# A macaron block on one core: the table of expert slots built on chip by products of one-hot rows and columns, in place of 256 indirect DMAs

## Chip, core and metric

The kernel runs on one core of one Trainium2 chip. The time is device microseconds of that core, from the start of the execution to its end. A run of the kernel before takes 3189.19 us as the median of three (3188.40 to 3189.47). The profile was taken in one execution of 3187.64 us, in which the core's span is 3186.0 us. Engines: TensorE (PE; PEld is its weight load), VectorE (DVE), ScalarE (ACT), GpSimd (POOL) and SyncE (SP), which only issues DMAs here.

## What is computed

A block of feed-forward, attention, feed-forward on 8192 tokens of 256 channels, in fp32:

```python
x = x + 0.5 * ffn(layernorm(x))          # routed to experts
x = x + attention(layernorm(x))          # linear attention, 4 sequences of 2048
x = x + 0.5 * ffn(layernorm(x))

def ffn(x):                              # T = 8192, 8 experts, top 2, cap = 2560 slots each
    logits = clip(x @ Wr); top_v, top_i = top_k(logits, 2)
    top_p = softmax over the two
    pos = rank of this (token, choice) among all earlier ones of the same expert
    kept = pos < cap
    xe[expert, pos] = x[token]           # set for what is kept
    ye = (silu(xe @ W1) * (xe @ W3)) @ W2
    out[token] += top_p * kept * ye[expert, pos]
```

## The kernel before

It has four phases, each a block in which every engine runs its own queue in the order written; a phase ends when all engines have ended theirs.

- **Routing phase** (`route_phase`): 64 chunks of 128 tokens in 8 groups of `NR` = 8 chunks, group g in buffer s = g % 2. Per group, VectorE normalises the rows (`Norm.run`: statistics, moments, then eight tensor_scalar, L161), TensorE transposes them through four PSUM banks (`transposes`, L233), ScalarE copies them to SBUF (`keep_xnT`, L240), TensorE makes the logits (`logits`, L249), VectorE chooses two experts (`choose`, L257 to L285), TensorE ranks the choices (`ranks`, L300 to L304), VectorE turns ranks into slots (`place`, L315 to L347). VectorE's order is: choose g, place g, normalise g+2. ScalarE's is: copy of the raw rows to x1, `keep_xnT` g, store of the normalised rows, exponent (`weigh`). At the end ScalarE and VectorE split the weights of expert 0 in a high and a low part (L648, L687), and SyncE loads those of expert 1 once that is done; it waits for them before the phase ends.
- **The slot table**: for each of 8 x 2560 slots a token number and half its weight, in a DRAM tensor of (20480, 2), filled with spare tokens at the start. `enter` (L349) issues on GpSimd one indirect DMA for each chunk and each of the two choices, 16 a group, 128 a phase; each scatters 128 entries. Slot n stands in row n % 128 and column n // 128 of a table of 128 x `SCOLS` = 160, which the expert phase loads into SBUF (L790).
- **Expert phase** (`expert_phase`, e1 and e2): tiles of 256 slots; GpSimd gathers the rows by the token numbers (L805), TensorE multiplies in three products of high and low parts in fp32r (`mm3`, L81 to L83), GpSimd adds the weighted rows to the accumulator with indirect DMAs (L813).
- **Middle phase** (`middle_phase`): attention on 64 chunks as a pipeline over steps n, and the routing of the second feed-forward in groups of 8 chunks beside it, one group behind: with g, c = divmod(n, 8), ranks and placing of group g-1 stand at c = 3. The table's scatters are issued by GpSimd behind each placing. The first matmuls of a step are L1103, then L1109, the scores L1119, attention L1127 and L1139.

The order of the routing phase around the change on ScalarE:

```python
def step(g, s, i):
    act.wait_ge(x_loaded[s], 16 * i + 16)
    act.dma_start(group(x1_g, g), xin[s][:]).then_inc(x_copied[s], 16)
    r.keep_xnT(act, g)
    act.dma_start(group(xn_g, g), xn[s][:]).then_inc(xn_stored[s], 16)
    r.weigh(act, g)
```

Of the kernel before, what the change touches and what calls it, by code (L numbers as in the profile page):

```python
# [18 lines left out]
F32 = mybir.dt.float32  # L19
# [29 lines left out]
NR = 8  # L49
GR = T // (NR * P)  # L50
# [4 lines left out]
DROPPED = 1.0e6  # L55
RSQRT_SEED = float(0x5F3759DF)
# [4 lines left out]
MGS = NCH // MG  # L61
PAIR = 2 * HD
# [104 lines left out]
class Router:  # L167
# [6 lines left out]
    def __init__(self, m, k, n, rank_bank, table, bufs, rank_at=0, turn_banks=None, lg_bank=None):  # L174
        self.k, self.n, self.table = k, n, table
# [22 lines left out]
        self.at = m.sb("r_at", [P, n, TOPK])  # L198
        self.entry = [m.sb(f"r_entry{b}", [P, n, TOPK, 2]) for b in range(bufs)]
        self.entry_at = [m.sb(f"r_entry_at{b}", [P, n, TOPK], I32) for b in range(bufs)]  # L200
        self.bufs = bufs
# [11 lines left out]
        self.entry_ready = m.sem("r_entry_ready")  # L213
        self.entered = [m.sem(f"r_entered{b}") for b in range(bufs)]
        self.seen_ready = m.sem("r_seen_ready")
        self.count_made = m.sem("r_count_made")

# [89 lines left out]
    def place(self, dve, g, b, entered):  # L307
        self.place_first(dve, g)
        self.place_rest(dve, g, b, entered)
# [18 lines left out]
    def place_rest(self, dve, g, b, entered):  # L328


        n, entry, entry_at = self.n, self.entry[b], self.entry_at[b]
# [10 lines left out]
        token = self.k.token[:].rearrange("p (g c) -> p g c", c=n)  # L342
        token = token[:, g] if isinstance(g, int) else token[:, bass.ds(g, 1)].rearrange("p o c -> p (o c)")
        dve.tensor_copy(entry[:, :, :, 0].bitcast(I32), token.unsqueeze(2).broadcast_to([P, n, TOPK]))
        dve.tensor_scalar(entry[:, :, :, 1], self.prob[:], 0.5, None, ALU.mult)
# [3 lines left out]
    def enter(self, pool, g, b):  # L349
        wait_alone(pool, self.entry_ready, g + 1, self.k.passed)  # L350
        for c in range(self.n):
            for j in range(TOPK):
                pool.indirect_dma_start(
                    self.table, bass.IndirectOffsetOnAxis(ap=self.entry_at[b][:, c, j:j + 1], axis=0),
                    self.entry[b][:, c, j, :], None,
                    bounds_check=SLOTS - 1, oob_is_err=False).then_inc(self.entered[b], 16)
# [6 lines left out]
    def tiles(self, dve, ntile, first_tile):  # L363
# [3 lines left out]
        dve.tensor_scalar(cnt, self.rank_bank[:, self.RANK_AT:self.RANK_AT + E], float(CAP), float(TS - 1), ALU.min, ALU.add)  # L367
# [15 lines left out]
class Setup:  # L383


    def __init__(self, m, k, inputs, bank_b, bank_m):
# [11 lines left out]
        self.masks0, self.masks = m.sem("su_masks0"), m.sem("su_masks")  # L398
        self.means_made, self.centered = m.sem("su_means_made"), m.sem("su_centered")
# [24 lines left out]
    def make_masks(self, pool):  # L424
# [10 lines left out]
        pool.iota(k.spare[:], pattern=[[P, TS // P]], base=T, channel_multiplier=1)  # L435
        pool.memset(k.ones[:], 1.0).then_inc(masks0, 1)
# [20 lines left out]
    def numbers(self, dve):  # L457
        k = self.k
        dve.wait_ge(self.masks0, 1)
        dve.tensor_copy(k.expert[:], k.expert_i[:])  # L460
        dve.tensor_copy(k.region[:], k.region_i[:])

        dve.tensor_scalar(k.parity_i[:], k.parity_i[:], HD, None, ALU.bitwise_and)
        dve.drain()
        dve.tensor_scalar(k.odd[:], k.parity_i[:, 0:1], 0.5, None, ALU.is_gt)
        dve.tensor_scalar(k.even[:], k.parity_i[:, 0:1], 0.5, None, ALU.is_lt)

# [97 lines left out]
def route_phase(nc, k, attention, x_in, xn_out, x1_out, out, tables, w, slot_a, raw, raw_loaded, tiles_out):  # L565
# [4 lines left out]
    with ExitStack() as ctx:  # L570
# [4 lines left out]
        unfilled = m.sb("unfilled", [P, SCOLS, 2])  # L575
        turn_banks = [m.ps(f"turn{i}") for i in range(4)]
        r = Router(m, k, NR, m.ps("rank"), tables[0], 2, turn_banks=turn_banks, lg_bank=m.ps("lg"))
        norm = Norm(m, "n", NR)
# [5 lines left out]
        w_low = m.sem("w_low")  # L584
        blank = m.sem("blank")
# [15 lines left out]
        with nc.Block() as block:  # L601
# [25 lines left out]
            def _(act):  # L627
                act.wait_ge(blank, 1)
                for i in range(2):
                    act.dma_start(tables[i].rearrange("(p n) c -> p (n c)", p=P),  # L630
                                  unfilled[:].rearrange("p n c -> p (n c)")).then_inc(cleared, 16)
# [4 lines left out]
                def step(g, s, i):  # L636
# [5 lines left out]
                    if isinstance(g, int) and g == 1:  # L642
                        su.keep_heads(act)

                rounds(act, step)
# [3 lines left out]
                act.wait_ge(cleared, 16 * 5)  # L649
# [756 lines left out]
```

## Time and profile before

| | us |
|---|---|
| median of three runs | 3189.19 |
| profiled execution | 3187.64 |
| its span | 3186.0 |
| TensorE busy | 2938.3 (92%) |
| VectorE busy | 1413.9 (44%) |
| ScalarE busy | 1201.6 (38%) |
| GpSimd busy | 1174.9 (37%) |

The page of the profile cuts the span in 40 slices of 79.65 us; each digit is the busy share of a slice in tenths, PEclk the granted clock of TensorE in tenths of full speed:

```profile
PE   4429999999999999998999993999999999999998
DVE  7623434343434343434777772434434343434343
POOL 4753333333333333330113215333343434343433
PEclk7559999999999999998999996999999999999999
```

The first three slices, in which TensorE is busy 4, 4 and 2 tenths, are the routing phase and the change to the first expert phase. The middle phase lies in the slices from the 19th, where VectorE is busy 7 tenths, to the 24th; the slice behind them, with TensorE at 3, holds the change to the second expert phase. A busy TensorE is not one at its peak: matmuls are pipelined, and their ends are modelled.

### The profile page before, as it was taken

The numbers are of one execution on the slowest core, as the hardware profiler recorded it, in microseconds if no ns is written. First come the engines' busy times: TensorE is split into PE (matmuls) and PEld (weight loads), VectorE is DVE, ScalarE is ACT, GpSimd is POOL, SyncE is SP. The second block draws the span as 40 slices with busy tenths as digits, with TensorE's granted clock in tenths as the row PEclk, the third lists the DMA queues.
The fourth block names the chain that finished last, engine by engine and source line by source line (L and its number), as shares of the span: only waits on it lengthen the run. The fifth ranks groups of instructions, "written<-read, shape, count | busy, mean of one in ns | idle before, by whom it ended". The sixth has DMA issues, their size and how long they took to land. (4 is left out here: it accounts for less than half of the span.)

```text
span 3186.0 us, 68238 instructions
## 1 busy us (share of the span) xinstructions
PE 2938.3 (92%) x25886; PEld 2843.1 (89%) x25887; DVE 1413.9 (44%) x3386; ACT 1201.6 (38%) x2383; POOL 1174.9 (37%) x1520
## 2 busy tenths in 40 slices
PE   4429999999999999998999993999999999999998
PEld 4429999999999999996888882999999999999998
DVE  7623434343434343434777772434434343434343
ACT  1213434343434343433444441434434343434343
POOL 4753333333333333330113215333343434343433
PEclk7559999999999999998999996999999999999999
DMA  8423131322313131111211103313132213222211
GB/s 263 126 56 68 31 68 31 68 55 45 69 28 71 29 69 28 31 30 41 68 41 55 55 28 92 70 27 73 26 72 59 39 26 72 66 33 66 33 26 30
DMA packets 153037, 180.48 MB, mean 57 GB/s; under 512 B 22065, under 2 KB 126769, under 8 KB 152945
## 3 DMA queue, kind: packets, MB, share of 16 engines
q0 software_dynamic: 61376, 72.67, 14.1%
q1 hardware_dynamic: 73824, 88.72, 9.0%
q10 hardware_dynamic: 17744, 17.89, 1.7%
q8 instruction: 55, 0.90, 0.1%
q14 instruction: 38, 0.30, 0.0%
HBM read 107.84 MB, written 71.37 MB: 56 GB/s over the span
## 5 line engine op out<-in xcount | busy, mean ns | idle before, releaser
L975 DVE TENSOR_TENSOR e_hid<-e_ps,e_gate 128x512 f32<-128x512 f32 x540 | 373.0, 691 | 1047.7 <-ACT e_gate L935 1047.7
L81 PE MATMUL e_ps<-e_xT_hi,c_wa_hi 128*128 128x256 f32 x2144 | 608.5, 284 | 3.9 <-DVE e_xT_lo L969 3.0
L81 PE MATMUL e_ps<-e_xT_hi,e_wb_hi 128*128 128x256 f32 x2176 | 609.4, 280 | 0.0
L82 PE MATMUL e_ps<-e_xT_lo,e_wb_hi 128*128 128x256 f32 x2176 | 609.0, 280 | 0.0
L83 PE MATMUL e_ps<-e_xT_hi,e_wb_lo 128*128 128x256 f32 x2176 | 608.9, 280 | 0.0
L82 PE MATMUL e_ps<-e_xT_lo,c_wa_hi 128*128 128x256 f32 x2144 | 607.6, 283 | 0.0
L83 PE MATMUL e_ps<-e_xT_hi,c_wa_lo 128*128 128x256 f32 x2144 | 603.6, 282 | 0.0
L979 DVE TENSOR_TENSOR e_h_lo<-e_hid,e_h_hi 128x512 fp32r<-128x512 f32 x540 | 373.9, 692 | 376.9 <-ACT e_h_hi L937 376.9
L935 ACT ACTIVATE e_gate<-e_ps 128x512 f32<-128x512 f32 x540 | 322.1, 596 | 545.5 <-PE e_ps L83 544.8
L937 ACT ACTIVATE e_h_hi<-e_hid 128x512 fp32r<-128x512 f32 x540 | 341.4, 632 | 420.7 <-DVE e_hid L975 420.7
L813 POOL DMA_INDIRECT x<-e_yrow,e_y_token x140 | 225.5, 1611 | 655.9 <-ACT e_yrow L948 632.8
L813 POOL DMA_INDIRECT out<-e_yrow,e_y_token x138 | 222.4, 1611 | 650.8 <-ACT e_yrow L948 348.9
L81 PEld LDWEIGHTS e_ps<-e_xT_hi,c_wa_hi 128*128 128x128 f32 x2144 | 404.1, 188 | 5.9 <-issue 5.9
L82 PEld LDWEIGHTS e_ps<-e_xT_lo,e_wb_hi 128*128 128x128 f32 x2176 | 409.3, 188 | 0.0
L83 PEld LDWEIGHTS e_ps<-e_xT_hi,e_wb_lo 128*128 128x128 f32 x2176 | 409.2, 188 | 0.0
L81 PEld LDWEIGHTS e_ps<-e_xT_hi,e_wb_hi 128*128 128x128 f32 x2176 | 409.2, 188 | 0.0
L83 PEld LDWEIGHTS e_ps<-e_xT_hi,c_wa_lo 128*128 128x128 f32 x2144 | 408.6, 191 | 0.0
L82 PEld LDWEIGHTS e_ps<-e_xT_lo,c_wa_hi 128*128 128x128 f32 x2144 | 404.7, 189 | 0.0
L805 POOL DMA_INDIRECT e_xrow<-normed_rows,e_token x274 | 332.4, 1213 | 176.9 <-POOL e_token L834 118.7
L81 PE MATMUL e_psy<-e_wb_hi,e_h_hi 128*128 128x256 f32 x1088 | 313.1, 288 | 0.0
L83 PE MATMUL e_psy<-e_wb_hi,e_h_lo 128*128 128x256 f32 x1088 | 307.3, 282 | 0.0
L81 PE MATMUL e_psy<-c_wa_hi,e_h_hi 128*128 128x256 f32 x1072 | 306.2, 286 | 0.0
(232 smaller groups left out, 5204.4 us busy)
## 6 DMA issues: line engine op xcount, KB each, us to landing
raw<-w SPq DMA_DIRECT2D x204, 256.0 KB
r_xin<-x SPq DMA_DIRECT2D x8, 1024.0 KB, 6.9
x<-r_xin ACTq DMA_DIRECT2D x8, 1024.0 KB, 4.6
normed_rows<-r_xn ACTq DMA_DIRECT2D x8, 1024.0 KB, 6.6
mi_x<-x SPq DMA_DIRECT2D x8, 1024.0 KB, 8.1
out<-mi_x SPq DMA_DIRECT2D x8, 1024.0 KB, 5.2
normed_rows<-mi_xn SPq DMA_DIRECT2D x8, 1024.0 KB
e_xrow<-normed_rows,e_token POOLq DMA_INDIRECT x274, 3.0
```

Source lines behind the costliest of these rows:

```text
L81: pe.matmul(out, a[0], b[0], start=first, stop=False)
L82: pe.matmul(out, a[0], b[1], start=False, stop=False)
L83: return pe.matmul(out, a[1], b[0], start=False, stop=last)
L805: pool.indirect_dma_start(xrow[:, sub, :], None, xn, bass.IndirectOffsetOnAxis(ap=token[:, sub:sub + 1], axis=0), bounds_check=ROWS - 1, o ...
L813: pool.indirect_dma_start(acc, bass.IndirectOffsetOnAxis(ap=y_token[:, sub:sub + 1], axis=0), yrow[:, sub, :], None, bounds_check=ROWS - 1 ...
L935: act.activation(gate[:, j % 2, :], ps1[j % 2][:], ACT.Silu).then_inc(gated, 1)
L937: act.activation(h[0][:, j * 512:(j + 1) * 512], hid[:, j % 2, :], ACT.Copy).then_inc(h_high, 1)
L975: dve.tensor_tensor(hid[:, j % 2, :], ps3[j % 2][:], gate[:, j % 2, :], ALU.mult).then_inc(hid_ready, 1)
L979: dve.tensor_tensor(h[1][:, at], hid[:, j % 2, :], h[0][:, at].bitcast(F32), ALU.subtract).then_inc(h_ready, 1)
```

## The change

The DRAM tables, their filling, the scatters and the load of the entries go. The table is now a sum of matrix products. For each chunk and each of the two choices there is a one-hot matrix of rows (128 tokens x 128, `picked_row`) and one of columns scaled by three values (128 tokens x 3 x 160, `picked_col`: the token's mark, the high and the low part of its weight). `tabulate` multiplies the first by the second, 16 fp32r products of 480 columns a group, added up in a PSUM bank: over all groups in the routing phase, and over one group at a time in the middle phase, where VectorE adds it to an SBUF tile (`keep_table`). `read_table` turns the sums into token numbers and weights.

The one-hot matrices are made by GpSimd for chunks 0 to 4 of a group of the routing phase (`pick`, 4 operations a pair of chunk and choice) and by VectorE (`pick_rows`, 2 operations a pair) with ScalarE (`spread`, 3 a pair) for chunks 5 to 7. In the middle phase GpSimd makes all of them, except in the last group, where it makes those of chunks 0 to 3 and VectorE and ScalarE the others. `tabulate` of group g-1 stands behind the ranks of group g in the routing phase, and at c = 6 between scores and attention in the middle phase. There is one set of one-hot matrices, so the picks of a group wait for the table of the one before. In the routing phase the eight scalings of the normalisation move from VectorE to ScalarE, behind the rest of its step, and the banks for the transposes are three.

```diff
-        dve.scalar_tensor_tensor(self.at[:], self.row[:], float(SCOLS), self.col[:], ALU.mult, ALU.add)
-        wait(dve, self.entered[b], entered)
...
-        dve.tensor_tensor(entry_at[:], self.at[:], self.drop[:], ALU.add).then_inc(self.entry_ready, 1)
...
+        dve.tensor_scalar(self.half[:], self.prob[:], 0.5, None, ALU.mult)
+        dve.drain()
+        dve.tensor_copy(self.rowf[b][:], self.row[:])
+        dve.tensor_tensor(self.colf[b][:], self.col[:], self.drop[:], ALU.add)
+        dve.tensor_copy(self.high[b][:], self.half[:])
+        dve.drain()
+        dve.tensor_tensor(self.low[b][:], self.half[:], self.high[b][:].bitcast(F32),
+                          ALU.subtract).then_inc(self.placed, 1)
...
+    def pick(self, pool, g, b, chunks):
+
+        k = self.k
+        pool.wait_ge(self.placed, g + 1)
+        wait(pool, self.tabled, g)
+        for c in chunks:
             for j in range(TOPK):
-                pool.indirect_dma_start(
...
+                pool.tensor_scalar(self.picked_row[:, c, j, :], k.steps[:, 0:P], self.rowf[b][:, c, j:j + 1], None,
+                                   ALU.is_equal)
+                for v, scalar in enumerate(self.scalars(g, b, c, j)):
+                    ins = pool.tensor_scalar(self.picked_col[:, c, j, v, :], k.steps[:], self.colf[b][:, c, j:j + 1],
+                                             scalar, ALU.is_equal, ALU.mult)
+        ins.then_inc(self.picked, 1)
+
+    def pick_rows(self, dve, g, b):
+
+        k = self.k
+        dve.drain()
+        wait(dve, self.tabled, g)
+        for i, c in enumerate(self.shared):
+            for j in range(TOPK):
+                dve.tensor_scalar(self.at_col[:, i, j, :], k.steps[:], self.colf[b][:, c, j:j + 1], None, ALU.is_equal)
+                ins = dve.tensor_scalar(self.picked_row[:, c, j, :], k.steps[:, 0:P], self.rowf[b][:, c, j:j + 1], None,
+                                        ALU.is_equal)
+            ins.then_inc(self.col_ready, 1)
+
+    def spread(self, act, g, b, ready):
+        act.wait_ge(self.placed, g + 1)
+        for i, c in enumerate(self.shared):
+            act.wait_ge(self.col_ready, ready + i + 1)
+            for j in range(TOPK):
+                for v, scalar in enumerate(self.scalars(g, b, c, j)):
+                    ins = act.activation(self.picked_col[:, c, j, v, :], self.at_col[:, i, j, :], ACT.Copy, scale=scalar)
+            ins.then_inc(self.spread_ready, 1)
+
+    def tabulate(self, pe, g, first, last, shared=None):
+
+        n, out = self.n, self.table_bank[:, 0:VALUES * SCOLS]
+        pe.wait_ge(self.picked, g + 1)
+        if shared is not None:
+            pe.wait_ge(self.spread_ready, shared)
+        for c in range(n):
+            for j in range(TOPK):
+                ins = pe.matmul(out, self.picked_row[:, c, j, :], self.picked_col[:, c, j].rearrange("p v s -> p (v s)"),
+                                start=(first and c == 0 and j == 0), stop=(last and c == n - 1 and j == TOPK - 1))
+        ins.then_inc(self.tabled, 1)
...
-        turn_banks = [m.ps(f"turn{i}") for i in range(4)]
...
+        turn_banks = [m.ps(f"turn{i}") for i in range(3)]
...
-                def step(g, s, i):
+                def ln(g, s, i):
+                    act.wait_ge(n_ready, g + 1)
+                    wait(act, xn_stored[s], 16 * i)
+                    norm[s].scaled(act, lambda c: xin[s][:, c, :], xn[s], r.xn_ready)
+
+                def step(g, s, i, last=False):
                     act.wait_ge(x_loaded[s], 16 * i + 16)
...
                     r.keep_xnT(act, g)
...
+                    r.spread(act, g, s, len(SHARED) * g)
+                    if not last:
+                        ln(g + 2, s, i + 1)
...
                 def ln(g, s, i):
                     dve.wait_ge(x_loaded[s], 16 * (i + 1))
-                    wait(dve, xn_stored[s], 16 * i)
-                    norm.run(dve, lambda c: xin[s][:, c, :], xn[s], r.xn_ready)
+                    for c in range(NR):
+                        norm[s].statistics(dve, xin[s][:, c, :], c)
+                    norm[s].moments(dve, n_ready)
...
                     r.choose(dve, g)
-                    r.place(dve, g, s, 16 * NR * TOPK * i)
+                    r.place(dve, g, s)
+                    r.pick_rows(dve, g, s)
...
                     wait(pe, r.rank_read, g)
                     r.ranks(pe, g)
+                    if not (isinstance(g, int) and g == 0):
+                        table(g - 1)
...
+                    if c == TAB and g >= 1:
+                        wait(pe, v_kept, min(n + 3, NCH))
+                        if g == MGS:
+                            pe.wait_ge(r.count_read, 1)
+                        r.tabulate(pe, g - 1, True, True, len(LAST_SHARED) if g == MGS else None)
```

`ALONE` is range(0, 5), `SHARED` range(5, 8), `LAST_ALONE` range(0, 4), `LAST_SHARED` range(4, 8), `VALUES` 3, `TAB` 6.

## Rows read from the trace of the kernel before

**Rows 1.** Windows: busy us (x) of PE, PEld, DVE, ACT, POOL; clock, DMA, GB/s.

```profile
33.00:204.00 171.00, 62.41 (x418) 60.65 (x416) 95.16 (x550) 24.19 (x40) 130.60 (x128) 0.56 0.48 148
...
1480.00:1932.00 452.00, 445.81 (x5145) 370.54 (x5141) 324.71 (x1160) 206.91 (x601) 109.64 (x112) 1.00 0.15 46
```

**Rows 2.** Timeline, VectorE, routing phase (start us, us, line, tiles, count).

```profile
22.07 2.67 DVE L161 TENSOR_SCALAR r_xn<-r_xin,r_n_mv,r_n_rstd 128x256 f32<-128x256 f32 x8
...
91.12 0.21 DVE L257 TENSOR_SCALAR r_r_lg<-r_lg 128x64 f32<-128x64 f32 x1
...
94.08 0.23 DVE L285 TENSOR_TENSOR r_r_chosen<-r_r_oh 128x64 bf16<-128x64 f32 x1
...
98.14 2.71 DVE L133 BATCH_NORM_STATS2 r_n_stats<-r_xin 128x6 f32<-128x256 f32 x8
...
104.83 2.74 DVE L161 TENSOR_SCALAR r_xn<-r_xin,r_n_mv,r_n_rstd 128x256 f32<-128x256 f32 x8
...
157.79 6.58 DVE L687 TENSOR_TENSOR c_wa_lo<-raw,c_wa_hi 128x6144 fp32r<-128x6144 f32 x1
```

**Rows 3.** Timeline, GpSimd, end of the routing phase and start of the experts.

```profile
157.79 0.98 POOL L353 DMA_INDIRECT table<-r_r_entry,r_r_entry_at  x1 [0.30 <-issue]
159.07 6.16 POOL L353 DMA_INDIRECT table<-r_r_entry,r_r_entry_at  x1 [0.30 <-issue]
...
206.82 0.52 POOL L844 MEMSET e_yrow<- 128x512 f32 x1 [3.01 <-POOLq L601]
```

**Rows 4.** Timeline, SyncE's queue, end of the routing phase.

```profile
164.40 15.27 SPq L553 DMA_DIRECT2D raw<-w  x12
```

**Rows 5.** Timeline, TensorE, routing phase and start of the experts.

```profile
28.68 0.24 PE L300 MATMUL r_rank<-r_r_chosen,c_before 128*128 128x64 bf16 x1 [7.17 <-DVE r_r_chosen L285]
...
79.21 3.67 PE L233 MATMUL r_turn<-c_ident,r_xn 128*128 128x128 f32 x16
82.67 3.92 PE L249 MATMUL r_lg<-c_wr,r_r_xnT 128*128 128x8 f32 x32
...
217.79 1.12 PE L874 MATMUL e_psx<-c_ident,e_xrow 128*128 128x128 f32 x4 [68.65 <-DMA e_xrow<-normed_rows,e_token]
```

**Rows 6.** Timeline, ScalarE, routing phase and end of the middle phase.

```profile
80.36 0.60 ACT L240 ACTIVATE r_r_xnT<-r_turn 128x512 f32<-128x512 f32 x1 [3.53 <-PE r_turn L233]
...
1939.20 3.04 ACT L1235 ACTIVATE mi_xn<-mi_x,mi_n_shift,mi_n_rstd 128x256 f32<-128x256 f32 x6
```

**Rows 7.** Groups by line, middle phase (busy us, mean ns | idle before).

```profile
L1208 ACT ACTIVATE mi_qeo<-mi_qk,c_even 128x256 f32<-128x256 f32 x49 | 23.3, 476 | 0.0
```

**Rows 8.** Timeline, TensorE, start of the second expert phase.

```profile
1984.83 0.58 PE L81 MATMUL e_ps<-e_xT_hi,c_wa_hi 128*128 128x256 f32 x1 [1.50 <-DVE e_xT_lo L969]
...
1986.27 0.41 PE L81 MATMUL e_ps<-e_xT_hi,c_wa_hi 128*128 128x256 f32 x1
...
1987.95 0.28 PE L83 MATMUL e_ps<-e_xT_hi,c_wa_lo 128*128 128x256 f32 x1
1988.07 0.28 PE L81 MATMUL e_ps<-e_xT_hi,c_wa_hi 128*128 128x256 f32 x1
```

**Rows 9.** DMA issues to 230 us: queue, count, KB each, us to landing.

```profile
r_xin<-x SPq DMA_DIRECT2D x8, 1024.0 KB, 6.9
```

**Rows 10.** Timeline, TensorE, middle phase, chunk 6 of a group.

```profile
1569.44 0.71 PE L1127 MATMUL mi_yo<-mi_qT,mi_state 128*128 128x128 f32 x4
```

**Rows 11.** Timeline, VectorE, middle phase: placing of two groups.

```profile
1552.40 0.17 DVE L347 TENSOR_TENSOR mi_r_entry_at<-mi_r_at,mi_r_drop 128x16 int32<-128x16 f32 x1
...
1944.43 0.18 DVE L347 TENSOR_TENSOR mi_r_entry_at<-mi_r_at,mi_r_drop 128x16 int32<-128x16 f32 x1
```

**Rows 12.** Timeline, GpSimd, start: selects on 128 and on 8 elements.

```profile
2.94 0.29 POOL L445 TENSOR_SCALAR_AFFINE_SELECT c_causal<-c_causal 128x128 f32<-128x128 f32 x1
3.19 0.19 POOL L448 TENSOR_SCALAR_AFFINE_SELECT c_heads<-c_heads 128x8 f32<-128x8 f32 x1
```

**Rows 13.** Timeline, GpSimd, start of the second expert phase.

```profile
1970.65 0.53 POOL L844 MEMSET e_yrow<- 128x512 f32 x1 [3.02 <-POOLq L1059]
```

More of the change, by code:

```diff
@@ L49 @@
 NR = 8
+ALONE, SHARED = range(0, 5), range(5, NR)
 GR = T // (NR * P)
@@ L55 @@
 DROPPED = 1.0e6
+MIDDLE = T // 2
+VALUES = 3
 RSQRT_SEED = float(0x5F3759DF)
@@ L61 @@
 MGS = NCH // MG
+COUNT, TAB = 4, 6
+LAST_ALONE, LAST_SHARED = range(0, 4), range(4, MG)
 PAIR = 2 * HD
@@ L197, in __init__ @@
         self.drop = m.sb("r_drop", [P, n, TOPK])
[L198 to L201, printed above, removed]
+        self.rowf = [m.sb(f"r_rowf{b}", [P, n, TOPK]) for b in range(2)]
+        self.colf = [m.sb(f"r_colf{b}", [P, n, TOPK]) for b in range(2)]
+        self.half = m.sb("r_half", [P, n, TOPK])
+        self.high = [m.sb(f"r_high{b}", [P, n, TOPK], F32R) for b in range(2)]
+        self.low = [m.sb(f"r_low{b}", [P, n, TOPK]) for b in range(2)]
+        self.picked_row = m.sb("r_picked_row", [P, n, TOPK, P], F32R)
+        self.picked_col = m.sb("r_picked_col", [P, n, TOPK, VALUES, SCOLS], F32R)
+        self.at_col = at_col
+        self.unfilled = m.sb("r_unfilled", [P, SCOLS])
+        self.upper = m.sb("r_upper", [P, SCOLS])
+        self.tokenf = m.sb("r_tokenf", [P, SCOLS])
         self.more = m.sb("r_more", [P, E])
@@ L212, in __init__ @@
         self.rank_read = m.sem("r_rank_read")
-        self.entry_ready = m.sem("r_entry_ready")
-        self.entered = [m.sem(f"r_entered{b}") for b in range(bufs)]
+        self.placed = m.sem("r_placed")
+        self.picked = m.sem("r_picked")
+        self.col_ready = m.sem("r_col_ready")
+        self.spread_ready = m.sem("r_spread_ready")
+        self.tabled = m.sem("r_tabled")
         self.seen_ready = m.sem("r_seen_ready")
         self.count_made = m.sem("r_count_made")
+        self.count_read = m.sem("r_count_read")
     def start(self, dve):
@@ L562, in wait_raw, with route_phase @@
         eng.wait_ge(raw_loaded[q % 2], 16 * (PIECES // 2 * n + q // 2 + 1))
-def route_phase(nc, k, attention, x_in, xn_out, x1_out, out, tables, w, slot_a, raw, raw_loaded, tiles_out):
+def route_phase(nc, k, attention, x_in, xn_out, x1_out, out, entries, w, slot_a, raw, raw_loaded, tiles_out):
     ntile, first_tile = tiles_out
@@ L643, in step @@
                         su.keep_heads(act)
-                rounds(act, step)
+                    r.spread(act, g, s, len(SHARED) * g)
+                    if not last:
+                        ln(g + 2, s, i + 1)
+                ln(0, 0, 0)
+                ln(1, 1, 0)
+                step(0, 0, 0)
+                step(1, 1, 0)
+                with act.Fori(1, GR // 2 - 1) as i:
+                    for s in range(2):
+                        step(2 * i + s, s, i)
+                step(GR - 2, 0, GR // 2 - 1, last=True)
+                step(GR - 1, 1, GR // 2 - 1, last=True)
                 su.keep_fold(act)
@@ L692, in _, with table @@
                 su.make_masks(pool)
-                pool.wait_ge(cleared, 16 * 5)
-                rounds(pool, lambda g, s, i: r.enter(pool, g, s))
-                for s in range(2):
-                    pool.wait_ge(r.entered[s], 16 * NR * TOPK * (GR // 2))
+                pool.wait_ge(su.marks, 1)
+                for g in range(GR):
+                    r.pick(pool, g, g % 2, ALONE)
             @block.tensor
             def _(pe):
+                def table(g):
+                    known = isinstance(g, int)
+                    r.tabulate(pe, g, known and g == 0, known and g == GR - 1, len(SHARED) * (g + 1))
                 def step(g, s, i):
@@ L1082, in _ @@
                 for g in range(MGS):
-                    r.enter(pool, g, g % 2)
-                for b in range(2):
-                    pool.wait_ge(r.entered[b], 16 * MG * TOPK * (MGS // 2))
+                    r.pick(pool, g, g % 2, range(MG) if g < MGS - 1 else LAST_ALONE)
             @block.tensor
@@ L1244, in _ @@
                         r.weigh(act, g - 1)
+                    if c == 4 and g == MGS:
+                        r.spread(act, MGS - 1, (MGS - 1) % 2, 0)
                     if chunk(n + 2):
@@ L1315, in _ @@
                         mask(n + 1)
+                    if n == NCH + COUNT:
+                        r.tiles(dve, ntile, first_tile)
+                    if c == TAB and g >= 1:
+                        keep_table(g - 1)
                     if chunk(n):
@@ L1363, in macaron @@
     x1 = nc.dram_tensor("x1", (ROWS, D), F32).ap()
-    tables = [nc.dram_tensor(f"table{i}", (SLOTS, 2), F32).ap() for i in range(2)]
     weights = (w1, w3, w2)
```

126 lines of the change are left out of this document (76 added, 50 removed).

## Prediction, written before the changed kernel ran

> **What bounds the kernel now.** I read first busy time by stretch, then the timeline of each engine in one group of rows, then the places where one phase hands over to the next. Two stages matter. In the routing phase no compute engine is full: between 33 and 204 us TensorE is busy 62 us, VectorE 95, GpSimd 131 [rows 1]. GpSimd issues 128 scatters at 1.28 us each (0.98 busy, 0.30 issue; the pattern repeats without a gap), so 20.5 us for a group of eight chunks, and it is what ends the phase [rows 3]. VectorE needs about 16 us a group (from the choice at 91.12 to the next at 107.5, where L161's eight end) [rows 2]. In the middle phase TensorE is busy 446 of 452 us at a granted clock of 1.00 [rows 1], and GpSimd's scatters are hidden, except the last sixteen. The two expert phases do not change.
>
> **Routing phase: the new ring.** The scatters go, and with them GpSimd's 20.5 us a group. What replaces them runs round four engines, and the order of ScalarE's queue closes a ring. ScalarE's step g now ends with the normalisation of group g+2 (`ln`), which waits for VectorE's moments, and only behind it stand the copy of the residual and `keep_xnT` of group g+1; TensorE's logits of g+1 wait for `keep_xnT`, and VectorE's next choice waits for the logits. Before, `xn` came from VectorE itself and `keep_xnT` ran while VectorE was busy. From "chosen" of group g (the end of L285) to that of g+1:
> - ranks 0.6 with the hop, 0.9 until TensorE is free; then `tabulate(g-1)`, 16 matmuls of 480 columns in fp32r. An fp32r matmul of 256 columns starts every 0.21 us at the half clock, every 0.12 at the full one, and the clock rose 3.1 us after the dense stream began (1984.83 to 1987.95) [rows 8]. By columns 480 take 0.40 or 0.21 us. The granted clock of this phase is 0.56 on the mean [rows 1] and the table follows an idle stretch, so 8 at 0.40 and 8 at 0.21: 4.9 us (bounds 3.4 and 6.4). Together 5.8; this covers placing (3.8 us from chosen to 98.14 [rows 2]), whose operations are as many as before.
> - `pick_rows` waits for that table: 12 VectorE operations. Nearest row: the tensor_scalar with two per-partition scalars, 8 of 256 elements in 2.67 us [rows 2], 0.335 us each, of which 0.27 is one element per 1.04 ns. So 160 elements take 0.24, 128 take 0.20: 2.65 us (bounds 1.8, if they ran at twice that rate, and 5.3, see rival C). 8.5 us.
> - statistics and moments of g+2: 98.14 to 104.83, and 0.2 for the shift [rows 2]: 6.9. 15.4 us.
> - `ln` on ScalarE: eight of the middle phase's form (Identity, two per-partition operands, 256 columns), six in 3.04, so 0.49 each [rows 6]: 4.0, with the hop 4.1. `spread` lies before it, 18 operations of 160 columns; L1208's 0.48 us for 256 [rows 7] less 0.08 for 96 columns fewer (at VectorE's and GpSimd's 0.8 to 1.0 ns) and 0.1 of overlap is 0.29 each, 5.2 us, beginning at the first `col_ready`; it ends at 12, under the moments. 19.5 us.
> - issue of a DMA 0.4, first `keep_xnT` 0.60 [rows 6], the fourth pair's transposes, which now wait for a bank (three instead of four), 0.9, then the logits, 3.9 [rows 5]: 25.3 us.
> - choosing, 91.12 to 94.31 [rows 2]: 3.2. 28.5, and 0.5 for hops: **29 us**.
>
> GpSimd's own part (ten pairs) is 11 to 16 us and starts at 5.9, so it is hidden. The load of x(g+2) now waits for a copy that ScalarE issues 9 us before "chosen": at the load's 6.9 us [rows 9] for each of the two, of 1 MB, it lands at 5, needed at 8.5: hidden.
>
> Start: moments of groups 0 and 1 end at 13.5 and 20.4 us, ScalarE normalises until 24.5, then 5.8 to the logits and 3.2 to the choice: chosen(0) at 33.7, where ranks(0) started at 28.68 before [rows 5]. Group 1 has no table in front: 27. Then five rings of 29: chosen(6) at 205.7. Behind group 6 there is no `ln`: `spread` ends at 12, plus 5.8 and 3.2: chosen(7) at 227.
>
> **The end of the routing phase.** Two chains start there. The table: `tabulate(6)` to 5.9, GpSimd's pick 11, `tabulate(7)` 4.9, reading 2: 24. The weights: ScalarE's `spread` to 12, fold and `slot_a` 6, VectorE's L687 6.6 [rows 2]: 24.7, and only then SyncE loads expert 1, which it also waits for in this phase: its queue issues for 15.3 us from 164.40 on [rows 4], and I take 18 with the landing. That was hidden under the scatters; now it is the last: phase end at 227 + 43 = 270. From the next phase's first GpSimd operation (206.82) to its first TensorE operation (217.79) are 11.0 us [rows 3, 5]; with 1.2 for the change of block the experts start at 282 instead of 218: **+64 us**.
>
> **Middle phase.** On TensorE's path lie seven `tabulate` of 16 matmuls at the full clock, 0.213 each: 3.4 us, **+24**. VectorE's `keep_table` runs beside attention. GpSimd has 64 operations between placing (1552.57, the end of L347 [rows 11]) and the place of `tabulate`, behind the scores of chunk 6 (1569.44 [rows 10]): 16.9 us. No row shows a GpSimd tensor_scalar. The nearest, the affine select on 128 elements, has a spacing of 0.25 us and takes 0.29, against 0.19 on 8 [rows 12], so 0.83 ns an element: a pair (128 and three of 160) costs 1.06, sixteen 17.0, with the start 17.3. Late by 0.4: **+3** for seven. I take this end because the select is also a compare and a choice over one input; the other end, if the second arithmetic step costs as much again per element, is 1.5 a pair.
> The last group: placed at 1944.6 [rows 11], GpSimd's eight pairs to +8.8, sixteen products 4.9, keep and read 3.3, block end 1.2: the next block starts at 1962.8 instead of 1970.65 [rows 13]: **-8**.
>
> Sum: 64 + 24 + 3 - 8 = 83 us on the profiled execution's 3187.64 (its span 3186.0 and 1.6 around it): 3271. The median of the runs is 1.5 higher: **3272 us**.
>
> **A rule against the change.** The select's 0.83 ns an element says that GpSimd keeps pace with VectorE's 1.04 [rows 12, 2]. The Trainium skill, "GPSIMD Engine Reference", section 4.1, would leave elementwise work to VectorE, GpSimd being about twice as slow with two inputs and roughly at line rate with one. By its factor of two a pair would cost 1.84 us (an estimate from that page and VectorE's row) and the total would be about 3365; the row and the page's own exception for one input speak for the cheap end.
>
> **Rivals.**
> - B, GpSimd late in the middle: at 1.5 us a pair sixteen take 24.3 us with the start, 7.4 past the place of `tabulate`, seven times 52, less the 3 already counted, and 3.5 in the tail: 3325 us. For it: two steps and two per-partition scalars, of which the select has none. Against: the slope.
> - C, `pick_rows` and GpSimd's picks block each other, twice the 2.65 us in each ring: +18, 3290 us. For it: one scatter took 6.16 us while VectorE's L687 ran [rows 3, 2]. Against: L161's eight took 2.74 us with scatters beside them and 2.67 before the first scatter [rows 2]. The Trainium skill, "SBUF — State Buffer", section "Who interferes with whom", names this lock for a VectorE operation with two SBUF inputs or in a two-port mode; L687 has two inputs and agrees. That L161's form is outside those modes is my reading of its rate.
> - D, the other side: ScalarE's handover does not close the ring (`ln` and `keep_xnT` are covered), and a group goes at VectorE's pace, 15.7 us as now. Then chosen(7) comes at 28.6 + 7 x 15.9 = 140, the experts start at 195 instead of 218, -23, and with +24 and -8 (the +3 not needed) the total is 3182. Faster than before needs a ring under 16 us; ScalarE's 4.1 and the 5.8 behind it stand in the way, since VectorE has nothing to do there.
> - E, the table is not built as said, or an unseen cost (a slower fp32r product at 480 columns: by the 264-column fp32 rows at most double) adds 24 or more: over 3296.
>
> **Chances.** Forecast 0.63 (own range 3248 to 3298), B 0.16, C 0.08, D and what lies near it 0.07, E 0.06. Range: at the low end fast tables (-10), fast `pick_rows` (-6) and a ring shorter by 2 us (-12): 3243; at the high end B, and a little: 3335. A measurement tells 0.2%, 6.4 us, from no change: faster 0.05, the same 0.03, slower 0.92.
>
> **What would show it.** Right: "chosen" every 29 us in the routing phase; VectorE idle 9 to 10 us before each clipping of the logits; ScalarE waiting for the moments; SyncE's weight loads last before the expert phase; TensorE in the middle phase with 3.4 us more per eight chunks and waits under 1 us for the picks. Wrong: a ring of 16 to 20 us, or TensorE waiting several us in front of each table. The forecast falls with the ring: each us of it is 6 us of the total.

## The result, and the profile after

| | before | after |
|---|---|---|
| median | 3188.89 us | 3637.13 us |
| lowest to highest | 3187.42 to 3191.08 | 3636.41 to 3639.13 |
| ratio | | 1.1406, 95% interval 1.1393 to 1.1418 |
| span of the profiled execution | 3186.0 | 3636.5 |

The change makes the kernel 14% slower, 448 us. The forecast was 3272 us with a range to 3335: slower was right, the size was not. Experts do not change, so the rows at which they begin and end split the loss (first and last transposes of gathered rows by TensorE, L874 before and L971 after; the first transposes of the middle phase, L1094 before and L1193 after; "lost" is what each stretch adds to the one before it):

| | before | after | lost | forecast |
|---|---|---|---|---|
| first expert phase starts | 217.8 | 369.1 | 151.3 | 64 |
| middle phase starts | 1444.9 | 1598.1 | 1.9 | 0 |
| second expert phase starts | 1982.2 | 2432.8 | 297.4 | 19 |
| its last tile | 3168.1 | 3618.6 | -0.1 | 0 |

The page of the changed kernel, in 40 slices of 90.9 us:

```profile
PE   3442999999999999979665666539999999999998
POOL 5888333333333333312445555543333333333333
PEclk7555999999999999989878787869999999999999
```

TensorE, which was full in the middle phase before [rows 1], is now at 5 to 6 tenths in the slices from the 20th to the 26th, and its granted clock falls with it; GpSimd is at 8 tenths in the routing phase. GpSimd's timeline in the middle phase shows the new operations (start, us, line, tiles; in brackets the idle time before and what ended it). One pair stands here; sixteen follow each other without a gap:

```profile
1705.78 0.61 POOL L377 TENSOR_SCALAR mi_r_picked_row<-c_steps,mi_r_rowf 128x128 fp32r<-128x128 f32 x1 [111.82 <-DVE mi_r_low L359]
1706.39 0.89 POOL L380 TENSOR_SCALAR mi_r_picked_col<-c_steps,mi_r_colf,c_mark 128x160 fp32r<-128x160 f32 x1
1707.28 0.89 POOL L380 TENSOR_SCALAR mi_r_picked_col<-c_steps,mi_r_colf,mi_r_high 128x160 fp32r<-128x160 f32 x1
1708.16 0.89 POOL L380 TENSOR_SCALAR mi_r_picked_col<-c_steps,mi_r_colf,mi_r_low 128x160 fp32r<-128x160 f32 x1
1709.04 0.59 POOL L377 TENSOR_SCALAR mi_r_picked_row<-c_steps,mi_r_rowf 128x128 fp32r<-128x128 f32 x1
```

From row pick to row pick are 3.26 us here and 3.23 in the later pairs (one row pick and three column picks). The prediction priced a pair at 1.06, from an affine select [rows 12], and held 1.5 for the dear end. Sixteen pairs take 52 us where 17 are free (the 16.9 us of the prediction), and TensorE's timeline shows what that does to the table of the first group:

```profile
1721.39 1.15 PE L1218 MATMUL mi_sc<-mi_qeo,mi_kT 32*128 32x256 f32 x16
1757.80 5.10 PE L413 MATMUL mi_xv<-mi_r_picked_col,mi_r_picked_row 128*128 128x480 f32 x16 [35.27 <-POOL mi_r_picked_col L380]
1762.74 0.60 PE L1226 MATMUL mi_yo<-mi_qT,mi_state 128*128 128x128 f32 x4
```

The waits of the middle phase, in total, times and longest:

```profile
DVE mi_tab L1416 <- PE mi_xv L413: 298.9, 8, 41.3
PE mi_xv L413 <- POOL mi_r_picked_col L380: 278.7, 8, 38.3
```

Seven of the eight waits are 250 us together; the last, 28.9, belongs to the tail. The sixteen products of such a table take 5.1 us here and 5.1 to 6.5 in all seven (5.8 on the mean), not 3.4: they follow an idle stretch, and over these 5.1 us the granted clock was 0.70.

In the routing phase the same price closes another loop. TensorE's timeline of one group:

```profile
226.67 6.03 PE L413 MATMUL r_table<-r_r_picked_col,r_r_picked_row 128*128 128x480 f32 x16 [7.42 <-POOL r_r_picked_col L380]
232.54 1.47 PE L249 MATMUL r_turn<-c_ident,r_xn 128*128 128x128 f32 x12
247.58 1.09 PE L249 MATMUL r_turn<-c_ident,r_xn 128*128 128x128 f32 x4 [13.57 <-ACT r_r_xnT L256]
248.46 6.83 PE L265 MATMUL r_lg<-c_wr,r_r_xnT 128*128 128x8 f32 x32
```

Ten pairs (32.3 us), the table that waits for them and for which the next picks wait (6.0 here, 5.1 to 6.5 in the phase) and the hops make 38.5; "chosen" (L301) comes at 102.8, 142.2, 180.3, 218.5 and 258.3, every 38.9 us on the mean. Of the 87 us by which the first row of the table above exceeds its forecast, 62 stand ahead of the last "chosen" (289.5 where 227 was forecast) and 25 behind it. At that end the last picks wait for the table before, and the last table waits for them:

```profile
349.45 6.06 PE L413 MATMUL r_table<-r_r_picked_col,r_r_picked_row 128*128 128x480 f32 x16 [37.89 <-POOL r_r_picked_col L380]
355.54 0.33 DVE L420 TENSOR_SCALAR r_r_unfilled<-r_table 128x160 f32<-128x160 f32 x1 [23.91 <-PE r_table L413]
369.11 1.12 PE L971 MATMUL e_psx<-c_ident,e_xrow 128*128 128x128 f32 x4 [13.60 <-DMA e_xrow<-normed_rows,e_token]
```

### The profile page after: what moved, and what is told of

It reads as the page before. It is cut to its first block and busy times, and to the rows that moved or that the text cites. A ratio compares the mean times of both kernels' runs of the same rounds, so it can differ in the third digit from the quotient of the medians.

```text
span 3636.5 us, 69402 instructions
## 1 busy us (share of the span) xinstructions
PE 3039.8 (84%) x26142; PEld 2925.5 (80%) x26143; DVE 1442.0 (40%) x3484; ACT 1286.6 (35%) x2615; POOL 1579.7 (43%) x2065
```

## The experiments

Theory 1: the price of GpSimd's pair is the term that failed, in both phases; the ring over ScalarE, TensorE's 3.4 us a table and the tail are about as forecast. Rivals: the ring itself is longer than forecast; the products or the lowered clock cost the middle phase; GpSimd is slowed by VectorE beside it; a third cost hides behind GpSimd.

**What sets GpSimd's price.**

```diff
+                for o in col[4:8]:
+                    pool.tensor_scalar(o[:, 0:80], st[:, 0:80], s1, s2, ALU.is_equal, ALU.mult)
...
+                for o in col[24:28]:
+                    pool.tensor_tensor(o, st, st, ALU.mult)
```

> The changed kernel with 42 extra GpSimd operations at the start of the middle phase, where GpSimd is idle until the first placing; they write parts of the pick buffers that are overwritten later. They are: the pick's form on 160, 80 and 16 columns; one step instead of two; numbers in place of the per-partition scalars; fp32 instead of fp32r out; a product of two tensors; a copy; the row pick on 128; and one instruction that writes 480 columns. Theory 1 (the price is per element and belongs to GpSimd): 160 columns at 0.88 us a spacing, 80 at 0.46, 16 at 0.13, one step 0.8 or more, the 480-column one 2.6. Rival (the price is a fixed cost of each instruction, or of its scalars' fetch): 80 and 16 columns at 0.6 or more, 480 columns near 1.5. Rival (the second step, or the rounding to fp32r, doubles it): one step, or fp32 out, at 0.45 to 0.55. Rival (VectorE's operations beside it slow it): the extra operations, with a VectorE that has little to do, at under 0.6. Total unchanged, 3637.

Measured: 3632.5 us, a single execution. The timeline of GpSimd, four operations a row (two in the last):

```profile
1589.62 3.55 POOL L1186 TENSOR_SCALAR mi_r_picked_col<-c_steps,c_mark 128x160 fp32r<-128x160 f32 x4
1593.16 2.46 POOL L1188 TENSOR_SCALAR mi_r_picked_col<-c_steps,c_mark 128x80 fp32r<-128x80 f32 x4
1595.62 1.60 POOL L1190 TENSOR_SCALAR mi_r_picked_col<-c_steps,c_mark 128x16 fp32r<-128x16 f32 x4
1597.20 2.67 POOL L1192 TENSOR_SCALAR mi_r_picked_col<-c_steps,c_mark 128x160 fp32r<-128x160 f32 x4
1599.84 2.32 POOL L1194 TENSOR_SCALAR mi_r_picked_col<-c_steps 128x160 fp32r<-128x160 f32 x4
1607.65 1.68 POOL L1200 TENSOR_TENSOR mi_r_picked_col<-c_steps 128x160 fp32r<-128x160 f32 x4
1609.28 1.09 POOL L1202 CAST mi_r_picked_col<-c_steps 128x160 fp32r<-128x160 f32 x4
1612.71 3.90 POOL L1206 TENSOR_SCALAR mi_r_picked_col<-c_steps,c_mark 128x480 fp32r<-128x480 f32 x2
```

Each is the spacing times its count. The pick's form takes 0.89 us on 160 columns, 0.62 on 80, 0.40 on 16: a line of 0.35 us and 3.4 ns a column, on which the 480 columns (1.95) lie too. Neither pure theory holds: 0.35 us are fixed, the rest goes by the column. L1192 and L1194 leave the second step out, and L1194 takes a number for the scalar: 0.66 and 0.58. Two steps with numbers for both scalars cost 0.72 (2.88 us for four). With fp32 out it stayed at 0.88. A product of two tensors costs 0.41, a copy 0.27. So two steps with two per-partition scalars cost GpSimd over three times a copy of the same columns, and the affine select, 0.25 on 128 columns [rows 12], is near the copy. VectorE's picks (L391 and L392 in turn) start every 0.22 to 0.25 us. The last rival falls too: during the first four operations VectorE waits for data and does nothing, and they cost 0.89 us each all the same.

**The middle phase, with more or less time for the picks.**

```diff
-                    if c == TAB and g >= 1:
+                    if tabled_at(n) is not None:
...
+        def tabled_at(n):
+            if n == NCH + TAB:
+                return MGS - 1
+            g, c = divmod(n - AFTER, MG)
+            return g if c == 0 and 0 <= g < MGS - 1 else None
```

> The changed kernel, with the middle phase's table of a group six chunks later (twelve chunks after the group's end instead of six), so that GpSimd has 59 us instead of 17 for its 16 pairs; the last group's table stays where it was. Theory 1 (GpSimd's 3.23 us a pair is what the middle phase lost): six of the seven stalls of 35 us go, the seventh becomes about 28, and the products run at the full clock (3.4 us instead of 5.1 a table): 3637 - 217 - 12 = 3408, 3390 to 3425. Rival (the products, the bank or the lowered clock cost it): under 100 us gained, 3540 or more.

Measured: 3738.9 us, 102 more than the changed kernel. `AFTER` was 12 and should have been over 14: the table had moved two chunks earlier. So the expectation was not tested. Read afterwards as a table that comes earlier, the run fits theory 1: two chunks are 14.8 us, seven tables 103, and the eight waits grew from 278.7 to 377.6. Then with 20, six chunks later than the changed kernel:

> The changed kernel, with the middle phase's table of a group placed twenty chunks after the group's first chunk instead of fourteen (the run a2_late had twelve, so it moved the table two chunks earlier, not six later), so that GpSimd has 61 us for its 16 pairs. Theory 1 (GpSimd's 3.23 us a pair is what the middle phase lost): six of the seven stalls of 35 us go, the seventh becomes about 28, and the products run at the full clock: 3637 - 217 - 12 = 3408, 3390 to 3430. Rival (the products, the bank or the lowered clock cost it): under 100 us gained, 3540 or more.

Measured: 3401.65 us (ratio 1.0667, 1.0650 to 1.0685), in the range of theory 1: 235 us back from moving a table, with not one operation fewer. Two waits of 21.6 and 23.3 us are left, both behind the last chunk, and the others are gone (TensorE's timeline at the first group's table, where 35 us of waiting stood, and below it a window with the columns of [rows 1]):

```profile
1764.04 1.15 PE L1224 MATMUL mi_sc<-mi_qeo,mi_kT 32*128 32x256 f32 x16
1765.11 3.71 PE L413 MATMUL mi_xv<-mi_r_picked_col,mi_r_picked_row 128*128 128x480 f32 x16
1768.66 0.61 PE L1232 MATMUL mi_yo<-mi_qT,mi_state 128*128 128x128 f32 x4
...
1640.00:2090.00 450.00, 440.47 (x4917) 367.39 (x4916) 321.25 (x1139) 197.08 (x575) 311.83 (x386) 1.00 0.14 44
```

Without a wait a table takes TensorE 3.55 us, and from its first transposes to its last (L1199) the middle phase takes 496.7 us where it took 470.6: +26 for six tables. The forecast said 3.4 each. The clock over that table was 1.00. The last row, a window with TensorE busy 440 of 450 us at a clock of 1.00, answers to the second of [rows 1].

**The routing phase: who paces it.** First fewer chunks for GpSimd:

```diff
-ALONE, SHARED = range(0, 5), range(5, NR)
+ALONE, SHARED = range(0, 3), range(3, NR)
```

> The changed kernel with three chunks of eight for GpSimd in the routing phase instead of five; VectorE and ScalarE pick the other five. GpSimd's cycle falls from 32.3 + 5 to 19.4 + 5 us. Theory 1 (GpSimd paces the routing phase at 39 us a group; without it the ring over ScalarE does, at 31 to 34 with two more VectorE microseconds and the logits at 6.8): six periods shorter by 5 to 8 us and the last two pickings by 13 each: 3637 - 60 = 3577, 3555 to 3595. Rival (the ring over ScalarE already sets the 39 us): VectorE's and ScalarE's additional work makes it slower, 3640 to 3660.

Measured: 3589.8 us (1.1262, 1.1243 to 1.1281). "Chosen" comes every 34.1 us (100.46 to 236.97, four periods), and now GpSimd waits for the table, 94.6 us in seven times: the ring paces. Then VectorE normalising again, with five chunks for GpSimd and with three:

```diff
-                    for c in range(NR):
-                        norm[s].statistics(dve, xin[s][:, c, :], c)
-                    norm[s].moments(dve, n_ready)
+                    wait(dve, xn_stored[s], 16 * i)
+                    norm[s].run(dve, lambda c: xin[s][:, c, :], xn[s], r.xn_ready)
...
-                    if not last:
-                        ln(g + 2, s, i + 1)
```

> The changed kernel with one part undone: VectorE normalises the rows of the routing phase again. Theory 1 (GpSimd's cycle of 32.3 us for ten pairs, 5 for the table and hops paces the phase): the period stays 38 to 39 us, and only the start is 5 us earlier: 3625 to 3640. Rival (the ring over ScalarE sets the pace of the changed kernel): the period falls under 34 us, 3605 or less.

> The kernel a3_three (three chunks for GpSimd) with VectorE normalising the rows. Theory 1 (with three chunks the ring over ScalarE paces, 34.2 us a group; without it GpSimd's 19.4 us, the table and hops, 26 to 28): six periods shorter by 7 us and the start by 6: 3590 - 48 = 3542, 3528 to 3560. Rival (the ring is that of table, row picks and spread, whoever normalises): within 10 us of 3590.

Measured: 3634.6 us (1.1400, 1.1381 to 1.1419) and 3552.5 (1.1140, 1.1122 to 1.1159), against 3637 and 3590 with ScalarE normalising. With five chunks the second part of the change costs nothing that can be seen, since GpSimd is later anyway; with three it costs 37 us. In the first, TensorE waits for the picks (a row of the waits: in total, times, longest):

```profile
PE r_table L413 <- POOL r_r_picked_col L380: 84.3, 6, 14.3
```

And the second part of the change alone, in the kernel before:

> The kernel before with one part of the change alone: the rows of the routing phase normalised on ScalarE, queued behind the step as in the changed kernel. Theory (the ring of the prediction closes, here without tables and picks: placing 3.8, moments 6.9, ScalarE 4.1, hand-over and logits 5.8 to 8.7, choosing 3.2 = 23.8 to 26.7 us against the scatters' 20.5): slower by 3.3 to 6.2 us in each of six groups, 3189 + 20 to 37 = 3209 to 3226. Rival D (the hand-over does not close the ring): within 6 us of 3189. If VectorE were what paced the routing phase before, faster than 3183.

Measured: 3222.98 us (1.0111, 1.0094 to 1.0128): +36, at the upper end of theory's range. "Chosen" comes every 25.5 us (84.66 to 186.46, four periods) instead of about 16. The ring that the prediction drew is real without any table. Its timeline also shows a term that was too small (the last row is a window over the logits, with the columns of [rows 1]):

```profile
99.43 2.01 ACT L240 ACTIVATE r_r_xnT<-r_turn 128x512 f32<-128x512 f32 x4
100.15 6.97 PE L249 MATMUL r_lg<-c_wr,r_r_xnT 128*128 128x8 f32 x32 [11.22 <-ACT r_r_xnT L240]
...
100.15:107.10 6.95, 6.95 (x32) 6.87 (x32) 0.00 (x0) 1.29 (x3) 5.37 (x6) 0.50 0.99 293
```

The same 32 logits took 3.92 us before [rows 5]. There TensorE came from ranks and transposes without a pause, and its granted clock was 0.92 over them; here it had been idle for 11.2 us, and the window says 0.50. `keep_xnT` is not what holds it: ScalarE is done in 2.0 us. Here a stretch that was moved behind a wait had to be priced at the lower level of the clock.

**GpSimd by the forecast's price.** The next two leave most of the table out.

```diff
-                for v, scalar in enumerate(self.scalars(g, b, c, j)):
-                    ins = pool.tensor_scalar(self.picked_col[:, c, j, v, :], k.steps[:], self.colf[b][:, c, j:j + 1],
-                                             scalar, ALU.is_equal, ALU.mult)
+                ins = pool.tensor_scalar(self.picked_col[:, c, j, 0, 0:32], k.steps[:, 0:32], self.colf[b][:, c, j:j + 1],
+                                         self.scalars(g, b, c, j)[0], ALU.is_equal, ALU.mult)
```

> The changed kernel with GpSimd's pick cut to about the price that the prediction gave it: the row pick (0.585 us) and one operation on 32 columns (0.45 us) a pair, 1.04 instead of 3.23; the rest of the value columns stays zero, so most slots of the table are left unfilled (their tiles gather spare rows) and the output is not the reference's. Theory 1 (the price of GpSimd's pair is the failed term, and the logits at the lower clock, 6.97 instead of 3.9 us, are the second): ring 32 to 33 us, experts start at 303 (+85), middle phase +24 +3 -8: 3189 + 104 = 3293, 3280 to 3312. If a third cost hides behind GpSimd: over 3330. If the prediction's ring of 29 us was right: 3272.

> c2_cheap with VectorE normalising the rows (part of the table's values left out as there). Theory 1 (the ring over ScalarE is worth 11 us a group once GpSimd is out of the way; then VectorE paces: choosing 3.2, table 5.8, row picks 2.7, statistics and normalising 9.6, hops = 21.5 to 22): six periods shorter by 10.5 and the start by 6: 3293 - 69 = 3224, 3210 to 3245. Rival (table, row picks and spread make the ring, not ScalarE's order): within 15 us of c2_cheap. Rival D of the prediction put this case, at VectorE's old pace of 15.7 us, at 3182.

Measured: 3328.3 us (1.0442, 1.0425 to 1.0460) and 3281.4 (1.0295, 1.0277 to 1.0312), both above what was expected. The phases tell why. The first starts its experts at 298.5 (expected 303), and its middle phase takes 558.8 us, 21.5 more than before (forecast 19). But its second expert phase takes 1219.3 us from first to last tile instead of 1185.9: the wrong sums change the second routing, and 139 tiles run instead of 137 (all instructions that make one tile's transposes, with their count):

```profile
L975 PE MATMUL e_psx<-c_ident,e_xrow x556: 269/273/477, 298.5 to 3302.6; 128*128 128x128 f32 x186
```

(Four to a tile; the kernel before has x548.) Less these 33 us it stands at 3295 (expected 3293), and "chosen" comes every 30.9 us (96.94 to 220.51, four periods; forecast 29). The second, less 36, stands at 3246 against 3224: its period is 24.6 us, where 22 were expected. In the first run each phase is within 5 us of what was expected, so no large further cost hides behind GpSimd. And even with two thirds of GpSimd's work and the ring gone, in c3_cheap_dve, the table is slower than the scatters.

**Cheaper picks of the whole table.** One-step compares, and then three products of two tensors for all pairs at once:

```diff
+        for v in (1, 2, 0):
+            ins = pool.tensor_tensor(col[:, :, v, :], col[:, :, 0, :].bitcast(F32), value[:, :, v:v + 1].broadcast_to([P, n, SCOLS]), ALU.mult)
```

> The changed kernel with the same picks by other GpSimd instructions: one-step compares for the row and the column of each pair (0.585 and 0.66 us in the run a1_forms), then three products of two tensors for all pairs at once in place of three two-step operations a pair. From the 0.41 us of a product on 160 columns I estimate 1.0 to 1.3 ns an element: ten pairs 12.5 + 5 to 6 = 18 us instead of 32.3, sixteen 20 + 8 to 10 = 29 instead of 52. Theory 1 (GpSimd's price a pair is what failed, everything else follows): seven stalls shrink from 35 to 12 us (-161), the routing periods from 38.8 to about 32, the ring over ScalarE (-40), the last picks -25 and -12: about 3400, 3370 to 3430. Rival (GpSimd's rate is that of its port, whatever the instruction): sixteen pairs at 45 us or more, over 3550.

Measured: 3448.7 us (1.0816, 1.0798 to 1.0834), above the range. A product of 2560 columns takes 4.48 us, 1.75 ns a column where 1.0 to 1.3 was estimated from the short one; 16 pairs take 33.5 us, not 29. That is still 18 us less than the 52 of the two-step form, so the price hangs on the form of the instruction. Everything that helped, together:

> Everything that helped, together: picks as in b2_tensors, VectorE normalises, four chunks of eight for GpSimd in the routing phase, and the middle phase's table eighteen chunks after the group's first. Theory 1: GpSimd's cycle of 16.6 + 5 + 1.5 us or VectorE's of 22 to 23 paces the routing phase, 23.5 us a group, the experts start at 248 instead of 218 (+30); in the middle phase only the seven tables on TensorE are left (3.55 us each in b1_later, +25) and the last group costs about what it did. 3189 + 30 + 25 = 3244, 3230 to 3265: still slower than before. Rival (the scatters in DRAM cost something else, which now comes back): 3200 or less.

Measured: 3290.7 us (1.0323, 1.0305 to 1.0340). The middle phase is near what was expected (568.0 us, +31 on before, where 25 stood), the routing phase is not: a period of 30.0 us instead of 23.5. VectorE's and, below, GpSimd's timeline of the same stretch:

```profile
165.11 0.17 DVE L120 SCALAR_TENSOR_TENSOR r_n_rstd<-r_n_seed,r_n_rstd 128x8 f32<-128x8 f32 x1
165.35 2.21 DVE L116 TENSOR_TENSOR r_n_seed<-r_n_rstd 128x8 f32<-128x8 f32 x1
167.64 2.22 DVE L118 SCALAR_TENSOR_TENSOR r_n_seed<-r_n_seed,r_n_var 128x8 f32<-128x8 f32 x1
169.93 2.22 DVE L120 SCALAR_TENSOR_TENSOR r_n_rstd<-r_n_seed,r_n_rstd 128x8 f32<-128x8 f32 x1
172.22 0.17 DVE L116 TENSOR_TENSOR r_n_seed<-r_n_rstd 128x8 f32<-128x8 f32 x1
...
165.21 6.91 POOL L394 TENSOR_TENSOR r_r_picked_col<-r_r_picked_col,r_r_value 128x1280 fp32r<-128x1280 f32 x3
```

Three GpSimd products, and three VectorE operations on eight elements that end with them one by one: each waits for the product in flight. That is 6 us a group of VectorE's time, about what the period is too long. The last run cuts the products up:

> c1_mended with GpSimd's three products of 1280 columns (2.33 us each) cut into 24 products of 160 columns (0.41 us each in a1_forms). In c1_mended VectorE's 128x8 operations with two tensor inputs (L116, L118, L120) took 0.90 to 0.94 us on the mean beside those products, 0.17 in the kernel before. Theory (such a VectorE operation waits until GpSimd's instruction in flight is over, so long GpSimd instructions cost VectorE): they fall to 0.3 us or less, VectorE gains 4 to 5 us a group; GpSimd itself needs 3 us more a group, hidden where VectorE paces: the routing period falls from 29.9 to 26 or 27, in all 3291 - 20 to 28 = 3267, 3258 to 3280. Rival (the two engines merely share a rate, however the work is cut): the operations stay at 0.6 us or more on the mean, and the total rises by GpSimd's 3 us a group or stays, 3288 to 3310.

Measured: 3320.0 us (1.0414, 1.0396 to 1.0431), slower by 29 instead of faster by 24. In the routing phase the expectation held: L116, L118 and L120 fell to 0.32, 0.28 and 0.28 us on the mean, which is 5.5 us a group, the period to 27.2 (2.8 less), and the experts start at 275.0 instead of 292.3. In the middle phase it failed (timelines of GpSimd and VectorE, and a row of the waits):

```profile
1782.68 6.22 POOL L395 TENSOR_TENSOR mi_r_picked_col<-mi_r_picked_col,mi_r_value 128x160 fp32r<-128x160 f32 x15
1783.46 5.13 DVE L145 TENSOR_SCALAR mi_n_var<-mi_n_mv 128x8 f32<-128x8 f32 x1
...
PE mi_yo L1237 <- DVE mi_x L1410: 29.7, 7, 6.1
```

A VectorE operation on eight elements with one tensor input, 0.17 us in the kernel before, is held for 5.1 us, across about a dozen GpSimd products and not just one. It happens once in each of six groups, for 3.7 to 5.1 us, and each time L145 ends only when the last of the group's 48 products has begun. TensorE's attention then waits for VectorE (4.0 us in c1_mended, 29.7 here). The part with chunks grew by 36.7 us (490.7 to 527.4). Cutting the work up shortens one wait and lengthens another. Why an operation of this form is not let in between two products is open.

Best of the changed family with a complete table is c1_mended, 3.2% slower than before. None of the runs points to a version that beats the kernel before.

## Why the prediction was wrong, and where it was right

- **What failed: the price of a GpSimd pair**, "1.06, sixteen 17.0", with 1.5 for the other end. It is 3.23, beyond both ends. Put into the prediction's own steps it gives the result: 0.3 + 51.7 - 16.9 = 35.1 us late in the middle phase, measured 35.2 to 38.3; with products of 5.8 us on the mean, seven times that is 286 of the 288 us that the middle phase lost ahead of its tail; in the tail eight pairs at 3.23 instead of 1.06 turn -8 into +9, and from the last placing to the second experts are 46.8 us against 37.6 before [rows 11]: +9. The prediction's own sign of being wrong, TensorE waiting several us in front of each table, is what the trace shows. In the routing phase "hidden, 11 to 16 us" became 32.3 and closed a loop of 38.5 us.
- **How it failed.** The bounds were both drawn from one row, an operation without per-partition scalars, and its slope read from two points, 8 and 128 elements. The text even named what the select lacks ("two steps and two per-partition scalars") and put that under a rival with 0.16. The row was the nearest that the trace had, but no row bounded the form from above, and the range should have said so. The Trainium skill's factor of two ("GPSIMD Engine Reference", section 4.1), by which a pair would cost 1.84 us, erred on the same side; its exception for one input ("1-input is roughly line-rate"), on which the prediction leaned, does not hold for tensor_scalar in these rows: 0.66 us for the one-step compare on 160 columns against VectorE's 0.22 to 0.25, and 0.89 for the two-step form.
- **Right: the ring over ScalarE.** Forecast 29 us; 30.9 with cheap picks, and 25.5 in the kernel before with ScalarE's part alone. The logits, "3.9 us", take 6.8 to 7.0 at the lower clock and are the second term that was too small; the table took 5.1 to 6.5 where 4.9 stood (bounds 3.4 to 6.4). In the changed kernel itself the ring decides nothing, because GpSimd's loop is longer.
- **Right in size: TensorE's +24** (3.55 us a table, 26 for six tables with all between; the 0.12 us for 256 columns of [rows 8] give 3.6, not 3.4), and the end of the routing phase at a cheap price: 54.0 us from the last "chosen" to the experts with cheap picks (244.5 to 298.5), forecast 55. The mechanism is right too: in c2_cheap SyncE's weight loads, issued from 269.5 to 284.7, stand last, long after the table. In the changed kernel the table stands last instead.
- **Rival B** was the right mechanism at half its price. **Rival C** (row picks and GpSimd's picks block each other) is not seen in the changed kernel: VectorE's twelve one-step compares of a group take 2.7 to 3.0 us beside GpSimd's picks, where the forecast had 2.65 and the rival twice that; GpSimd's two-step picks take up to 0.96 us meanwhile instead of 0.89. Blocking shows elsewhere, above. **Rival D**, at 3182, falls: its mechanism by the kernel before with ScalarE's part alone, where the handover does close the ring (25.5 us instead of 16), and its time by c3_cheap_dve, which with ring and most picks away still gives about 3246. There VectorE waits for the table (1.7 us of a period of 24.0), makes its rows (2.9) and waits for the logits that come later (3.3). **Rival E**, a slower 480-column product, falls too: 0.22 us each at the full clock.

## What to carry to other kernels

Before work is given to an engine whose operation of that form the trace does not show, run that form alone, with its steps, its kinds of scalars and its width: here one run of ten forms told a factor of three that decided the whole change. A hidden step has a deadline; price it against the slack at the place where its result is awaited, since moving that place by six chunks gave back 235 us. Operations that replace an asynchronous DMA queue take time of an engine and of its neighbours: 256 scatters at 1.28 us, 328 us of GpSimd, were cheaper than the 200 pairs at 3.23 us, 646 us, that GpSimd made of the 256, and the other 56 cost VectorE and ScalarE time besides.

## What the runs showed of the hardware

- GpSimd's tensor_scalar with two steps and two per-partition scalars: 0.35 us and 3.4 ns a column (128 partitions, fp32). One step with one such scalar 0.66 us on 160 columns, with a number 0.58; a product of two tensors 0.41, and 1.75 ns a column on 2560; a copy 0.27. The output's rounding to fp32r costs nothing (0.89 with it, 0.88 without).
- GpSimd and VectorE hold each other up, both ways. In the changed kernel GpSimd's 0.6 us row pick took 6.59 us beside VectorE's split of the weights (two tensor inputs), as one scatter did before [rows 3]:

```profile
323.53 6.56 DVE L782 TENSOR_TENSOR c_wa_lo<-raw,c_wa_hi 128x6144 fp32r<-128x6144 f32 x1 [9.83 <-ACT c_wa_hi L745]
323.98 6.59 POOL L377 TENSOR_SCALAR r_r_picked_row<-c_steps,r_r_rowf 128x128 fp32r<-128x128 f32 x1
```

- The Trainium skill ("SBUF — State Buffer", section "Who interferes with whom") describes such a lock, held for a whole instruction by whoever issues first. L116 to L120 in c1_mended agree with it to the instruction (2.2 us each). The 3.7 to 5.1 us of L145 in d1_pieces do not: those waits outlast nine to twelve instructions of 0.41 us, and L145 has one tensor input.
- TensorE's 32 logits took 3.9 us right behind 4 us of other matmuls (granted clock 0.92) and 7.0 after 11.2 us of idling (0.50, the lower of its two levels). Sixteen fp32r products of 480 columns took 3.55 us at a granted clock of 1.00 and 5.1 us at 0.70.
